# Four experts' attentions and MLPs in one block, with neighbouring stages interleaved

### Which function is being tuned?

```python
def _encoder_layer(x, iw, ib, ow, ob, l1w, l1b, l2w, l2b, n1w, n1b, n2w, n2b):
    qkv = x @ iw.T + ib
    q, k, v = ...                                   # 16 heads of 8
    attn = softmax(einsum('bhqd,bhkd->bhqk', q, k) / sqrt(8))
    o = einsum('bhqk,bhkd->bhqd', attn, v)
    o = o @ ow.T + ob
    x = _layernorm(x + o, n1w, n1b)
    ff = relu(x @ l1w.T + l1b) @ l2w.T + l2b        # width 512
    return _layernorm(x + ff, n2w, n2b)
gate_weights * mask                                  # top 2 of 4 experts
return einsum('be,ebsd->bsd', gate_weights * mask, expert_outs)
```

### What does the change do?

All experts' stages from the first MLP on become parts of one block: an engine runs its program of each part in turn with no meeting between them. `mark` and `back_to` rewind the counters' bases so that each engine's program is written with the same ones. At the end of an MLP the residual add is moved ahead and VectorE and GpSimd split the next attention's first pair of sequences into high and low parts; at an attention's end VectorE makes the next MLP's first statistics and norm. The MLP's second norm is split: VectorE makes statistics, GpSimd the scale and shift, ScalarE applies them. The bias of V is turned, multiplied by the output weights and added to the output's bias (OB) instead of being added to V. The start values of the semaphores are set by TensorE and ScalarE, half each, instead of by GpSimd.

```diff
+def in_turn(s, parts, program):
+    bases = s.mark()
+    for part in parts:
+        program(part)
+        part.close()
+    s.back_to(bases)
+def run(nc, s, parts):
+    with nc.Block() as block:
+        @block.sync
+        def _(sp):
+            in_turn(s, parts, lambda part: part.sync(sp))
...
+    for part in parts:
+        part.close()
 class Projection:
     def tensor(self, pe, k, p, this, before):
...
+            if k == NG and self.bv is not None:
+                pe.transpose(m.ps[4][:, 0:S], self.bv, m.c("ident")).then_inc(s.bv_turned.sem, 1)
...
         if k == NG:
+            if self.bv is not None:
+                pe.wait_ge(*s.bv_ready(1))
+                pe.matmul(m.ps[4][:, S:2 * S], m.BVT, self.wo, start=True, stop=True).then_inc(s.ob_made.sem, 1)
+                pe.wait_ge(*s.ob_ready(1))
     def scalar(self, act, k, p, this, before):
...
-            if self.bv is None:
-                act.wait_ge(*s.v_done(g + 1))
-                act.activation(m.V[:, g * G:(g + 1) * G, :, 0:HD],
...
+            act.wait_ge(*s.v_done(g + 1))
+            act.activation(m.V[:, g * G:(g + 1) * G, :, 0:HD],
...
     def vector(self, dve, k, p, this, before):
...
-            for j in range(G):
-                last = dve.tensor_tensor(m.V[:, g * G + j, :, 0:HD],
-                                         m.ps[7][:, j * D:(j + 1) * D].rearrange("p (h d) -> p h d", h=H),
-                                         self.bv.rearrange("p (h d) -> p h d", h=H), ALU.add)
-            last.then_inc(s.v_ready.sem, 1)
+        if k == NG and self.bv is not None:
+            dve.wait_ge(*s.ob_made(1))
+            dve.tensor_tensor(m.OB, m.ps[4][:, S:2 * S], self.ob, ALU.add).then_inc(s.ob_ready.sem, 1)
+class Attention:
...
+    def split_ahead(self, i, q):
+        return self.previous is not None and isinstance(i, int) and i == 0 and q == 0
+    def first_low(self, pool):
+        t = Item(0, 0, 0)
+        pool.wait_ge(*self.s.hi_ready(1))
+        self.low(pool, t, 0)
+        self.low(pool, t, 1)
+    def tensor(self, pe):
+        if self.loaded is not None:
+            pe.wait_ge(*self.loaded)
+        if self.previous is not None:
+            pe.wait_ge(*s.res_added(0))
...
+    def scalar(self, act):
+        def step(i, q, on):
+            front.steps_of(lambda *at: front.scalar(act, *at), i, q)
+            if self.split_ahead(i, q):
+                self.previous.last_norm(act)
...
+    def vector(self, dve):
...
+            if on[0] and q % 2 == 0 and not self.split_ahead(i, q):
+                self.high(dve, Item(i, q, 0))
...
+            if self.following is not None and isinstance(i, int):
+                if i * RING + q == B + 4:
+                    self.following.first_stats(dve)
+                if i * RING + q == B + 6:
+                    self.following.first_norm(dve)
+class ExpertMlp:
...
+    def sync(self, sp):
+        if self.load is not None:
+            dst, src, sem = self.load
+            sp.dma_start(dst, src).then_inc(sem, 16)
+    def last_norm(self, act, g=-1):
+        act.wait_ge(*s.fin_scaled(g))
+        ln_finish(act, m.second, s.second, g, (NG - 1) % 2, G, lambda j: f.O[:, j, :],
+                  lambda j: f.ON[:, j, :]).then_inc(s.norm2.sem, 1)
     # gpsimd
+            if isinstance(k, int) and k == NG + 3 and self.following is not None:
+                self.following.first_low(pool)
...
+                if self.previous is not None:
+                    pool.wait_ge(*s.added((k + 1) * G - B))
-                    pool.tensor_tensor(f.YB[:, p], m.Y[:, dyn(k * G, G), :], bcast(w("ob"), 1, G),
-                                       ALU.add).then_inc(s.summed.sem, 1)
+                pool.tensor_tensor(f.YB[:, p], m.Y[:, dyn(k * G, G), :], bcast(m.OB, 1, G),
+                                   ALU.add).then_inc(s.summed.sem, 1)
-                    rstd_on(pool, m.second, s.second, k - 3, q, G)
+                ln_scales(pool, m.second, s.second, k - 3, q, G)
     # scalar, after the relus and the copy of the turned group
+            if on[2] and (k < NG + 1 or self.following is None):
+                g = k - 2
+                act.wait_ge(*s.fin_scaled(g))
+                ln_finish(act, m.second, s.second, g, p, G, lambda j: f.O[:, j, :],
+                          lambda j: f.ON[:, j, :]).then_inc(s.norm2.sem, 1)
     # vector
+            if on[3] and isinstance(k, int) and k == NG + 2 and self.following is not None:
+                self.following.high(dve, Item(0, 0, 0))
+            if on[2] and isinstance(k, int) and k >= NG:
+                add_rest(g, p)
...
-                    ln_stats(dve, m.second, s.second, g, p, G, lambda j: f.O[:, j, :], 1e-5)
+                ln_halves(dve, m.second, s.second, g, p, G, lambda j: f.O[:, j, :], 1e-5)
...
-                if on[2]:
-                    dve.wait_ge(*s.fin_scaled(g))
-                    ln_apply(dve, m.second, s.second, g, p, G, lambda j: f.O[:, j, :],
-                             lambda j: f.ON[:, j, :]).then_inc(s.norm2.sem, 1)
     # program, first block
         def _(pool):
-            for sig in s.all:
-                pool.sem_inc(sig.sem, CREDIT)
             pool.memset(m.Qd.bitcast(F32), 0.0)
             pool.memset(m.QB[:, 1].bitcast(F32), 0.0)
+        @block.tensor
+        def _(pe):
+            for sig in s.all[0::2]:
+                pe.sem_inc(sig.sem, CREDIT)
+        @block.scalar
+        def _(act):
+            for sig in s.all[1::2]:
+                act.sem_inc(sig.sem, CREDIT)
     # program, experts
         if e == 0:
+            run(nc, s, [attention])
             gates(nc, m, s)
-        expert_mlp(nc, m, s, we, e)
+            chain = [mlp]
+        else:
+            chain[-1].following, attention.following = attention, mlp
+            chain += [attention, mlp]
+    run(nc, s, chain)
```

More of the change, by code:

```diff
@@ L187, in new, with mark, back_to @@
         return self.all[-1]
+    def mark(self):
+        return [signal.base for signal in self.all]
+    def back_to(self, bases):
+        for signal, base in zip(self.all, bases):
+            signal.base = base
     def close(self, **counts):
@@ L191, in close, with _, pipeline @@
             signal.base += counts.get(signal.name, 0)
-def pipeline(eng, n, depth, step):
+def in_turn(s, parts, program):
[9 more added lines that the diff above has]
+            in_turn(s, parts, lambda part: part.sync(sp))
+        @block.gpsimd
+        def _(pool):
+            in_turn(s, parts, lambda part: part.gpsimd(pool))
+        @block.tensor
+        def _(pe):
+            in_turn(s, parts, lambda part: part.tensor(pe))
+        @block.scalar
+        def _(act):
+            in_turn(s, parts, lambda part: part.scalar(act))
+        @block.vector
+        def _(dve):
+            in_turn(s, parts, lambda part: part.vector(dve))
+    for part in parts:
+        part.close()
+def pipeline(eng, n, depth, step, first=0):
     head = (depth - 1) + (depth - 1) % 2
-    for k in range(head):
+    for k in range(first, head):
         step(k, k % 2, [0 <= k - d < n for d in range(depth)])
@@ L413, in close, with __init__, stacked @@
                 s.ct_loaded[q].base += 16 * (NG // 2)
[L416 to L430, removed]
+LAG_S, LAG_M, LAG_T, LAG_MIX, LAG_O, LAG_W, LAG_X = 3, 4, 5, 6, 7, 8, 9
+DEPTH_A = LAG_X + 1
+NC = B // 2
+CHUNK = 6 * 16
+class Attention:
+    def __init__(self, m, s, front, *, causal, scale, w_out, target, loaded=None, previous=None, following=None):
+        self.m, self.s, self.front, self.causal, self.scale, self.w_out, self.target = m, s, front, causal, scale, w_out, target
+        self.loaded, self.previous, self.following = loaded, previous, following
+    def stacked(self, t):
+        s = self.s
@@ L431, in stacked, with maxima_stacked @@
         return s.stacked[t.slot].sem, (t.round + 1) * CHUNK + s.stacked[t.slot].base
-    def maxima_stacked(t, back=0):
+    def maxima_stacked(self, t, back=0):
+        s = self.s
         return s.m_stacked[t.par].sem, (t.round * (RING // 2) + t.slot + 1 - back) * 16 + s.m_stacked[t.par].base
[L436 to L503, removed]
-                if causal:
-                    for j in range(HU):
-                        pe.matmul(m.ps[j][:, :], m.ident_bf[:, :], bcast(m.causal_bf[:, :], 1, NU), start=True,
-                                  stop=False, skip_group_check=True)
@@ new lines, in high @@
+    def high(self, dve, t):
+        m, s = self.m, self.s
+        dve.wait_ge(s.stacked[t.slot].sem, t.round * CHUNK + s.stacked[t.slot].base)
+        made = min(t.chunk // 2 + 1, NG) if isinstance(t.chunk, int) else NG
+        dve.wait_ge(*s.q_ready(made))
+        dve.wait_ge(*s.k_ready(made))
+        dve.tensor_scalar(m.SHI[:, t.slot].bitcast(U32), m.QK[:, :, dyn(t.chunk * PAIR, PAIR)].bitcast(U32), HIGH_BITS,
+                          None, ALU.bitwise_and).then_inc(s.hi_ready.sem, 1)
@@ new lines, in gpsimd, with step @@
+    def gpsimd(self, pool):
```

(163 more changed lines are left out.)

509 lines of the change are left out of this document (246 added, 263 removed).

### Where does the old version spend its time?

One profiled execution on the slowest core, in us unless ns is written; L12 is line 12 of the kernel. 1 busy time (PEld: TensorE's weight loads), 2 busy tenths in 40 slices (PEclk: granted clock), 3 DMA queues, 4 the chain that ended last, 5 costly groups with the idle time before them and its releaser, 6 DMA issues. The chain is left out here.

```text
span 3114.9 us, 71203 instructions
## 1 busy us (share of the span) xinstructions
PE 2533.4 (81%) x22052; PEld 1743.0 (56%) x22052; DVE 2163.5 (69%) x5405; ACT 1649.3 (53%) x3258; POOL 1784.8 (57%) x2125
## 2 busy tenths in 40 slices
PE   6879969999789998877999543897689779878973
PEld 4555636666546666534776532565456546555652
DVE  3764647777557776556776777786767767686867
ACT  4654567777337776213666621574257337535743
POOL 3744647666136664148886632585467537655854
PEclk9989989999999999989999676998899889999997
DMA  4221200000000000000000000120122012102200
GB/s 147 94 73 61 74 23 1 0 0 0 1 0 0 0 0 1 0 16 1 0 0 1 27 2 16 64 96 12 34 71 82 0 48 96 44 0 69 97 5 27
DMA packets 101694, 100.22 MB, mean 32 GB/s; under 512 B 10192, under 2 KB 98576, under 8 KB 100880
## 3 DMA queue, kind: packets, MB, share of 16 engines
q1 hardware_dynamic: 101520, 98.04, 9.6%
HBM read 17.06 MB, written 2.10 MB: 6 GB/s over the span
## 5 line engine op out<-in xcount | busy, mean ns | idle before, releaser
L632 DVE TENSOR_REDUCE small<-banks 128x8 f32<-128x1024 f32 x384 | 465.6, 1218 | 172.4 <-PE banks L511 170.6
L482 POOL CAST blocks<-stack 32x512 fp32r<-32x512 f32 x768 | 474.7, 618 | 89.8 <-PE banks L527 33.3
L589 ACT ACTIVATE ring<-banks 128x1024 f32<-128x1024 f32 x384 | 393.6, 1025 | 183.8 <-PE banks L527 176.8
L970 POOL TENSOR_TENSOR small<-small,C 128x4 f32<-128x4 f32 (+1 forms) x128 | 155.7, 1216 | 413.0 <-DVE small L933 410.4
L527 PE MATMUL banks<-blocks,stack 128*128 128x512 f32 x768 | 306.3, 477 | 23.0 <-ACT ring L589 11.6
L1146 ACT ACTIVATE arena<-banks,arena 128x128 f32<-128x128 f32 x512 | 192.2, 462 | 128.9 <-DVE arena L1223 128.9
L569 PE MATMUL banks<-ring 128*32 128x128 f32 x6144 | 210.4, 278 | 3.4 <-ACT ring L604 1.5
L462 POOL TENSOR_TENSOR arena<-arena,ring 128x256 f32<-128x256 f32 x192 | 140.2, 737 | 121.7 <-DVE ring L662 56.9
L1035 PE MATMUL banks<-W,arena 128*128 128x512 f32 x384 | 202.4, 611 | 2.6 <-ACT arena L1181 2.6
L569 PEld LDWEIGHTS banks<-ring 128*32 128x32 f32 x6144 | 158.7, 111 | 74.1 <-issue 42.2
L1023 POOL TENSOR_TENSOR arena<-arena,C 128x16 f32<-128x16 f32 x64 | 186.0, 2907 | 12.8 <-DVE arena L1249 12.4
(11 more groups left out here) (278 smaller groups left out, 6627.7 us busy)
## 6 DMA issues: line engine op xcount, KB each, us to landing
stack<-ring SPq DMA_DIRECT2D x384, 128.0 KB, 2.1
stack<-arena SPq DMA_DIRECT2D x192, 128.0 KB, 2.1
W<-experts SPq DMA_DIRECT2D x4, 1220.0 KB, 5.6
W<-weights SPq DMA_DIRECT2D x1, 4422.0 KB, 15.9
ring<-ctx_t SPq DMA_DIRECT2D x16, 256.0 KB, 2.8
blocks<-small SPq DMA_DIRECT2D x192, 16.0 KB
X<-x SPq DMA_DIRECT2D x4, 512.0 KB, 6.4
out<-X SPq DMA_DIRECT2D x8, 256.0 KB, 2.3
```

The source lines that it names most:

```text
L482: pool.tensor_copy(m.QB[rows, t.par, :, j, :], m.Qd[rows, t.slot, :, t.half].bitcast(F32)).then_inc(s.blocked.sem, 1)
L589: act.activation(m.PTS[:, (2 * t.at + u) % 3], m.banks[:, 4:6, :], ACT.Exp, scale=scale).then_inc(s.exped.sem, 1)
L632: dve.tensor_reduce(m.mxs[:, t.par, 2 * u:2 * u + 2, :], m.banks[:, 2 * u:2 * u + 2, :].rearrange("p j (r s) -> p j r s", r=NU), AXX, ALU. ...
L970: pool.tensor_tensor(m.rv[:, p, 0:n], m.ve[:, p, 0:n], m.c("minus_half")[:, 0:n], ALU.pow).then_inc(s.rstd.sem, 1)
```

### How long did it take before?

| what | value |
|---|---|
| time, median of 3 runs | 3120.34 us (3117.84 to 3130.46) |
| profiled execution, its own time / its span | 3116.69 / 3114.9 us |
| busy: PE, DVE, ACT, POOL | 2533.4, 2163.5, 1649.3, 1784.8 us |
| mean granted TensorE clock | 0.921 |
| DVE busy in 2470 to 2485 us (MLP of an expert) | 14.19 of 15 us |
| PE busy in 2470 to 2485 us | 10.92 of 15 us |
| PE busy in 2515 to 2525 us (between MLP and attention) | 0.08 of 10 us |

### What happened to the run time?

Faster: a run takes 2.8% less time than it did.

The changed kernel takes 3036.66 us (median of 4 runs, 3035.41 to 3042.43) against 3125.4 us for the kernel before (3117.84 to 3132.13) in the same comparison: a ratio of 0.972, 95% interval 0.969 to 0.975. The profiled execution took 3035.41 us, its span is 3033.5 us; the kernel before was profiled in an execution of 3116.7 us, one of its shorter ones, so the two profiles differ by 81 us where the medians differ by 89.

A forecast was written before the change was run, and what follows sets the result against it. The experts' last 900 us alternate between projection and attention bound by several engines and an MLP bound by VectorE. Boundaries 48, barriers 2, MLP 42, start 4, less 4 for the turned bias: 92 us, giving 3028 us, range 2990 to 3062.

The forecast's parts named there:

- The boundaries: Between experts' stages, where TensorE idles 10.2 and 7.4 us: 9 and 7 us gained, three times each, 48 us.
- other barriers: Around the first MLP: 2 us gained from barriers.
- the mis-sized term: Experts' MLPs: second normalization leaves VectorE, freeing some 2.6 us per group; 1.3 us counted, times 32 groups, 42 us.
- The 11.1 us per group: MLP's time per group before the change, from two normalizations per group and nine L940 in 50 us.
- the scale by n2w: In the MLP on GpSimd: waits for ScalarE's transposed copy and delays the next reciprocal root, so not all 2.6 us count.
- The values' bias: In the projection: moving it saves VectorE work where TensorE is the limit.
- the turned bias: Per expert: adds about 1 us, 4 us back in all.
- The start: First block: two engines in parallel halve the wait for GpSimd's memset and SyncE's last issue, 4 us gained.
- The way to slower: MLP round through TensorE, ScalarE, GpSimd to VectorE takes 13.5 us, not 11.1: costs 77 us, 3147 us; slower given 0.03.

### Why the prediction came out, and which steps of it missed

The main cause of the 89 us (3125.4 to 3036.7, ratio 0.972) is the joining of neighbouring stages: the six gaps between attentions and MLPs, in which TensorE did nothing, fell from 55.6 us to 1.9 us, 53.7 of the 81.4 us by which the profiled span shrank. With every stage in its own block and nothing made ahead, but all else as changed, 52 us of gaps came back and the kernel took 3090 us, 52 to 54 us more. The second cause is the norm that left VectorE: the four MLPs fell from 339.5 to 315.9 us, and with that norm alone back on VectorE they took 340.5 us and the kernel 3072. Setting the semaphores' start values on two engines let TensorE's first instruction come 3.6 us earlier.

**The boundaries.** The forecast took 9 us of each gap from MLP to projection, read as 10.2 us, 7 of each 7.4 us gap from attention to MLP, and 2 for other barriers, 50 in all; 53.7 were measured. The gaps from MLP to projection were 12.1, 10.2 and 11.3 us, and the one that was read was the shortest. The mechanism was the one forecast, and a run that kept the single block but made nothing ahead (3071 us) splits it: about 20 us come from the missing meeting, about 32 from the steps that are made ahead across a boundary. Without these the MLP's first transposes still come 5.6 us late, and the first scores follow the projection 4.8 us later, because VectorE splits off the high part of the first pair's Q and K, for which the scores wait, only behind its work for the end of the MLP.

**The MLP: the mis-sized term.** The forecast took 1.3 us per group over 32 groups, 42 us, from 2.6 us of VectorE's time that became free when the MLP's second norm left it; 23.6 us were measured. Two things were wrong in it. First, the 2.6 us were read from means of 468 and 905 ns, which held waiting: the four scalings take 1.11 us alone and 2.15 us beside a GpSimd operation. Without such waits the norm is about 1.3 us of VectorE's time, of which a new small operation takes 0.16 back. The round in the middle of an MLP, from one group's transposes on TensorE to the next group's, fell by 1.0 us, from 11.6 to 10.6. What had waited in it is now waited for in other small operations, 1.16 and 1.19 us instead of 0.16. Second, it was counted for all 32 groups, but only the last five of the seven rounds of an MLP gained clearly, the third 1.6 us and the later ones 0.9 to 1.2. The second stayed at 8.1 us, which TensorE sets: with half of TensorE's second product left out it took 6.3. The 11.1 us per group came from a count of one line in a window that began 21 us after the MLP's first transpose, behind its two short rounds.

The forecast named TensorE, ScalarE and the scale by n2w as what would bind next. In the middle of an MLP it is GpSimd with VectorE. With half of TensorE's second product left out the round stayed at 10.6 us, also where the product itself shrank from 3.7 to 1.95 us, while cutting one 1.27 us operation of GpSimd to 0.20 us brought it to 9.5 and the kernel to 3019 us. The path is the second norm's statistics on VectorE, six operations in a row on GpSimd, VectorE's first norm of a later group and the next statistics. The small operation of that first norm starts 0.13 us after a GpSimd operation and ends 0.02 us after that one's end. The Trainium skill, page "SBUF — State Buffer", section "Who interferes with whom", says that a VectorE instruction with two SBUF inputs contends with a GpSimd instruction that reads SBUF, and that the later one is blocked until the first is done. The trace agrees for GpSimd's operations on 128x512: VectorE's operations with two inputs that started behind one of them stretch to its end, 1.16 us against 0.16, while the statistics with one input keep their 0.86 us. It works the other way too: GpSimd's reciprocal root (128x4) took 1.51 us instead of 1.02 where it began 0.06 us after a two-input operation of VectorE. Behind such a root itself the trace shows no wait: four two-input operations of VectorE on 128x128, the first begun 0.12 us after the root, took 0.35 us each, as where GpSimd did nothing. The four scalings of one input, 2.15 us instead of 1.12 beside GpSimd, would have to be in a two-port mode to fit the same section; no run here tells that apart.

**The values' bias: a wrong step.** The forecast said that folding the bias of V into the output's bias, instead of adding it on VectorE, saves VectorE work where TensorE is the limit, so that nothing is gained, and charged 4 us for the turned bias. For the projection of the kernel before the trace bears this out: in the boundary that was read its first four groups, 2525.3 to 2537.3 us, show no wait of TensorE. Once the projection starts while VectorE is still at the end of the MLP, it no longer holds: with the bias alone back on VectorE, TensorE waited 5.95 us for VectorE after the first group, the three attentions took 23.6 us more, and the kernel took 3056 us, 15 to 19 more. The move is what lets the joined projection run without VectorE. The 4 us of cost stay open. The three attentions took 534.9 us before and 534.6 after, but before they began behind a gap, at 1.2 GHz. With every stage in its own block they begin so again, and with the bias moved they took 538.6 us, 3.7 more than before. Single attentions of one profile differ by up to 5.6 us (175.3 to 180.9), so neither number settles it.

**The start.** The forecast gave 4 us for setting the semaphores' start values on two engines instead of on GpSimd, and 3.6 were measured: GpSimd's memset began at 0.75 instead of 9.72 us, and SyncE's last issue of the first block came 3.6 us earlier. At the first MLP's first transpose the changed kernel was 2.6 us ahead, but that point moved by 8.6 us between executions of kernels that are the same up to there, so how much of the 3.6 us reaches the end is not shown.

**The sum.** 92 us were forecast and 89 measured, with the boundaries 4 us too low, the MLP 18 us too high, and 4 us charged for a cost that is not settled; the profiled spans give 81. The closeness is in part luck: the MLP's error is made good by the boundaries, by the charge and by the 8 us between profiles and medians. The way to slower, a round of 13.5 us through ScalarE and GpSimd, did not come: in the changed kernel GpSimd waited for ScalarE's norm only at the end of an MLP, 0.5 to 1.8 us at a time.

### What carries over to other kernels?

Where stages meet in a barrier, measure the gap on the engine that the next stage needs first, on both sides; here joining the stages alone gave back 20 of 52 us, and the rest came when the next stage's first steps no longer had to wait for the engine that finishes last. So move such small work (a bias, a first split) ahead or to an engine that is free. A mean duration in a profile can hold waiting for a shared port: read an operation alone and beside its neighbour before you count its removal, and look for which operations will wait in its stead. Count a saving over the rounds that it sets, and take the rounds one by one, as the first ones can be bound otherwise.

### What was not expected of the hardware?

VectorE operations on 128x4 elements with two inputs took 0.16 us alone and up to 1.19 us when GpSimd had just begun one on 128x512, and ended within 0.03 us of it. Beside GpSimd's root on 128x4, which takes 1.02 us itself, VectorE's two-input operations showed no such wait.

When TensorE's work in a round was halved, its granted clock fell to 1.2 GHz more often (a mean of 0.84 to 0.86 in the MLPs against 0.92 to 0.96), and at 1.2 GHz the half product took 3.62 us, as much as the whole one at 2.4 GHz (3.74).

GpSimd's addition of the output's bias to a group (128x512) took 1.27 us in the changed kernel, with the bias in the ring buffer, and 1.09 us in the kernel before and in the run with the values' bias back on VectorE, where it lies beside the weights. By line over the whole kernel, first the changed one, then that run:

```profile
L2035 POOL TENSOR_TENSOR ring<-arena,ring 128x512 f32<-128x512 f32 x32 | 40.5, 1265 | 5.0 <-POOLq L1923 4.7
```

```profile
L2030 POOL TENSOR_TENSOR ring<-arena,W 128x512 f32<-128x512 f32 x32 | 34.9, 1091 | 5.0 <-POOLq L1918 4.7
```

This is 5.6 us over 32 groups on the engine that sets the round in the middle. The rounds show less of it: four rounds per MLP are 0.16 to 0.19 us shorter, 3 us in all. Another 3.3 of the 8.2 us by which that run's MLPs were shorter lie at the ends of two MLPs, where the changed kernel ran 3.4 us at 1.2 GHz (13.9 us from the last transposes to the last product instead of 12.3), and have nothing to do with it. Why the place matters stays open: another GpSimd operation with an operand beside the weights (L2026) took 1.27 us as well.
